# Sixteen-head attention with two kinds of keys: where in a step the maxima and the outputs are turned

## The edit

The outputs of a step are turned in two halves, in the third and fourth slot of the next pass of eight slots, where one turn in the eighth slot stood before, and VectorE normalises them between the two maxima of the fifth slot. The queries are put into bank 7 in the seventh slot, three of the four tiles of maxima are turned in the eighth and the last one in the first slot of the next step. The two stirring matmuls ahead of the queries are gone, and there are five more slots in the loop, which hold no more than the last turn and normalisation.

```diff
-        BODIES = EXPS + EXP_AFTER + 6
+        BODIES = EXPS + EXP_AFTER + 11
...
-                done = s - 1 if r == 4 and s >= 1 else None
+                done = s - 1 if r == 4 and 1 <= s <= STEPS else None
...
                 if k < EXPS:
                     maxima(2 * k)
+                if r == 4 and s >= 2:
+                    output(s - 2)
+                if k < EXPS:
                     maxima(2 * k + 1)
-                if r == 7 and s >= 1:
-                    output(s - 1)
...
-            def turn_maxima(s):
-
-                g, a = divmod(s, 2)
-                stir(7, 2)
-                pe.matmul(ps[:, 7, :], ident_r[:, :], q_max[:, g, :], start=True, stop=False, skip_group_check=True)
-                pe.wait_ge(s_amax, 16 * (s + 1))
-                for qt in range(T):
-                    last = pe.matmul(ps[:, 7, qt * P:(qt + 1) * P], mx[:, a, qt, :], ident_r[:, :],
-                                     start=False, stop=True, skip_group_check=True)
-                last.then_inc(s_mps, 1)
+            def queries_put(s):
+
+                if s >= 3:
+                    pe.wait_ge(s_onrm, s - 2)
+                elif s >= 1:
+                    pe.wait_ge(s_shift, s)
+                else:
+                    pe.wait_ge(s_vaug, 1)
+                pe.matmul(ps[:, 7, :], ident_r[:, :], q_max[:, s // 2, :], start=True, stop=False,
+                          skip_group_check=True)
+
+            def turn_maxima(s, qt):
+
+                pe.wait_ge(s_amax, 16 * s + 4 * (qt + 1))
+                last = pe.matmul(ps[:, 7, qt * P:(qt + 1) * P], mx[:, s % 2, qt, :], ident_r[:, :],
+                                 start=False, stop=True, skip_group_check=True)
+                if qt == T - 1:
+                    last.then_inc(s_mps, 1)
...
-            def turn_output(s):
-
-                pe.wait_ge(s_oT, s + 1)
-                for t in range(T):
+            def turn_output(s, half):
+
+                if half == 0:
+                    pe.wait_ge(s_oT, s + 1)
+                    pe.wait_ge(s_shift, min(s + 3, STEPS))
+                    if s >= 1:
+                        pe.wait_ge(s_onrm, s)
+                for t in (2 * half, 2 * half + 1):
                     last = pe.transpose(ps[:, 7, t * P:(t + 1) * P], oT[:, t * P:(t + 1) * P], ident)
-                last.then_inc(s_ops, 1)
+                if half == 1:
+                    last.then_inc(s_ops, 1)
...
+                if r in (2, 3) and s >= 2:
+                    turn_output(s - 2, r - 2)
+                if r == 6 and s + 1 < STEPS:
+                    queries_put(s + 1)
+                if r == 7 and s + 1 < STEPS:
+                    for qt in range(T - 1):
+                        turn_maxima(s + 1, qt)
                 if r == 0 and 0 <= s < STEPS:
-                    pe.wait_ge(*free)
-                    turn_maxima(s)
-                    free = (s_shift, s + 1)
-                if r == 7 and s >= 1:
-                    pe.wait_ge(*free)
-                    turn_output(s - 1)
-                    free = (s_onrm, s)
+                    turn_maxima(s, T - 1)
```

More of the change, by code:

```diff
@@ L1508, in _ @@
             stir(7, 3)
-            free = (s_vaug, 1)
             for k in range(BODIES):
```

## The computation

```python
def _L1_attn_ref(x, W_Q, W_K, W_V, W_K_prime, W_O, alpha):   # HEADS = 16, HEAD_DIM = 8
    q = _heads(x @ W_Q.T, B, T)
    k = _heads(x @ W_K.T, B, T)
    v = _heads(x @ W_V.T, B, T)
    kp = _heads(x @ W_K_prime.T, B, T)
    attn = softmax(einsum('bhqd,bhkd->bhqk', q, k) / SCALE)
    out_std = einsum('bhqk,bhkd->bhqd', attn, v)
    attn_p = softmax(einsum('bhqd,bhkd->bhqk', q, kp) / SCALE)
    out_p = einsum('bhqk,bhkd->bhqd', attn_p, v)
    out = alpha * out_std + (1.0 - alpha) * out_p
    return out.transpose(0, 2, 1, 3).reshape(B, T, C) @ W_O.T
```

## Where the time went without the edit

| | |
|---|---|
| median of 3 runs | 340.63 us (340.28 to 369.97) |
| the profiled execution | 341.09 us, span 339.6 us on its slowest core |
| TensorE (PE) busy | 287.3 us, 85% |
| VectorE (DVE) busy | 227.5 us, 67% |
| ScalarE (ACT) busy | 177.8 us, 52% |
| maxima, L1035 on VectorE | 81.0 us in 128 |
| exponentials, L688 on ScalarE | 69.5 us in 128 |
| stirring, L1290 on TensorE | 54.8 us in 209 (whole kernel) |

### Profiler output for the unedited kernel

The page is one execution under the profiler, slowest core; times in us unless marked ns, Lnnn a source line. Parts: engine busy times, 40 slices in busy tenths (PEclk is TensorE's granted clock), DMA queues, the critical chain, the costliest instruction groups (busy, mean ns, idle before and its releaser), DMA issues.

```text
span 339.6 us, 6009 instructions; the slowest of 8 cores (337.4 to 339.6 us)
## 1 busy us (share of the span) xinstructions
PE 287.3 (85%) x2221; PEld 159.1 (47%) x2221; DVE 227.5 (67%) x623; ACT 177.8 (52%) x357; POOL 97.4 (29%) x101
## 2 busy tenths in 40 slices
PE   0599999999999999999999988768778776877872
PEld 0385645544444444444443343335557353555741
DVE  3751673365888988988890047988973697897363
ACT  1273032204238887887886713376584357658510
POOL 2442209420070000000000011668641066855110
PEclk9999999999999999999999999999999999999997
DMA  6997000000232000000000000001100010110001
GB/s 143 327 316 274 13 0 3 2 0 2 77 103 54 0 3 2 0 2 0 3 2 0 2 1 0 18 16 30 34 18 2 0 31 0 34 33 15 3 0 32
DMA packets 7085, 13.53 MB, mean 40 GB/s; under 512 B 1952, under 2 KB 3104, under 8 KB 6928
## 3 DMA queue, kind: packets, MB, share of 16 engines
q1 hardware_dynamic: 6624, 12.58, 12.9%
q10 hardware_dynamic: 432, 0.57, 0.6%
HBM read 9.08 MB, written 0.26 MB: 28 GB/s over the span
## 4 chain that ended last, share of the span: by engine, by line
PE 55%; DVE 16%; issue 7%; ACT 7%; DVEq 6%; POOL 3%; DMA 3%; ACTq 0%; POOLq 0%
PE ps L1473 11%; PE ps L1435 8%; PE ps L1290 8%; PE ps L1461 5%; DMA w<-wl 3%; ACT l_p L787 3%; PE ps L1378 2%; PE ps L1297 2%; PE ps L1393 2%; PE ps L1664 2%; DVE ssq L1128 2%; DVEq L1175 2%; DVEq L1129 2%; POOL rn L560 1%; DVE arena L1143 1%
## 5 line engine op out<-in xcount | busy, mean ns | idle before, releaser
L1035 DVE TENSOR_REDUCE mx<-ps 128x1 fp32r<-128x512 f32 x128 | 81.0, 685 | 10.9 <-PE ps L1435 9.6
L688 ACT ACTIVATE arena<-ps 128x512 f32<-128x512 f32 x128 | 69.5, 597 | 15.7 <-PE ps L1461 14.0
L1290 PE MATMUL ps<-calm 128*128 128x512 bf16 x209 | 54.8, 381 | 2.3 <-ACT kT L764 2.3
L1473 PE MATMUL ps<-arena,v_aug 128*32 128x256 f32 x512 | 40.3, 390 | 0.8
L560 POOL TENSOR_TENSOR rn<-ssq,small 128x8 f32<-128x8 f32 x16 | 27.6, 1724 | 21.1 <-DVE ssq L1131 21.1
L1435 PE MATMUL ps<-kk,q_max 32*128 32x512 f32 x128 | 33.0, 495 | 0.0
L1290 PEld LDWEIGHTS ps<-calm 128*128 128x128 bf16 x209 | 18.1, 99 | 29.0 <-issue 8.1
L787 ACT ACTIVATE l_p<-ps,l_nb,l_sc 128x128 f32<-128x128 f32 x64 | 24.1, 460 | 9.1 <-DVE l_nb L1176 9.0
L1566 PE MATMUL ps<-wqkv_sb,hT 128*128 128x512 f32 x48 | 24.7, 613 | 4.1 <-ACT hT L728 2.1
L1461 PE MATMUL ps<-q_exp,kk 32*128 32x512 f32 x128 | 27.6, 411 | 0.0
L522 POOL TENSOR_TENSOR ln_rs<-ln_ve,small 128x2 f32<-128x2 f32 (+1 forms) x10 | 8.2, 824 | 59.9 <-DVE ln_ve L865 32.1
(11 more groups left out here) (241 smaller groups left out, 511.3 us busy)
## 6 DMA issues: line engine op xcount, KB each, us to landing
arena<-x SPq DMA_DIRECT2D x4, 448.0 KB, 11.0
arena<-arena SPq DMA_DIRECT2D x14, 128.0 KB, 2.4
wqkv_sb<-wqkv SPq DMA_DIRECT2D x1, 1536.0 KB, 13.8
kk<-near SPq DMA_DIRECT2D x14, 64.0 KB, 2.1
fw_sb<-fw SPq DMA_DIRECT2D x1, 682.0 KB, 14.9
wa_sb<-ew_a SPq DMA_DIRECT2D x1, 640.0 KB, 8.3
wd_sb<-ew_d SPq DMA_DIRECT2D x1, 640.0 KB, 10.3
arena<-c_rot SPq DMA_DIRECT2D x1, 512.0 KB, 9.4
```

The source lines that it names most:

```text
L688: act.activation(prob[:, w % 3, 2 * jp + i, :], ps[:, exp_bank(m), :], ACT.Exp, scale=HD ** -0.5).then_inc(s_exp, 1)
L1035: dve.tensor_reduce(mx[:, s % 2, qt, c:c + 1], ps[:, 3 + n % 3, :], AX.X, ALU.max, negate=True).then_inc(s_amax, 1)
L1290: pe.matmul(ps[:, bank, :], calm[:, 0:P], calm[:, :], start=True, stop=True)
L1473: last = pe.matmul(ps[32 * j:32 * j + 32, 6, half], v_aug[:, kt, 4 * (s // 2) + j, :], prob[:, w % 3, j, half], start=(kt == 0 and h == 0) ...
```

## Measured

Change in run time: +1.0%.

The kernel after the change takes 344.63 us (median of 4 runs, 343.0 to 345.51) against 340.65 us before: a ratio of 1.0101, with a 95% interval of 1.0076 to 1.0125. The forecast was 338.9 us, with a range of 336.6 to 341.2 us. On a second chip the pair gave 344.26 against 341.0 us, a ratio of 1.0082 (1.005 to 1.0113). The change makes the kernel about 1% slower.

The account below looks back on a forecast made before the run. TensorE, coupled to VectorE through three score banks, was taken to bound the attention steps. Six steps at 0.15 us (0.9 us) plus 0.43 us for each end turn summed to 1.8 us: 340.6 becomes 338.9 us, range 336.6 to 341.2.

Parts of the forecast that it names:

- TensorE, with work for all but 0.13 us of 12: In the attention steps TensorE is almost always occupied, while VectorE is busy 10.70 us of 12; a step lasts 11.98 us.
- The two stirs: Two stirring matmuls removed per attention step, claimed to cost 0.22 us each, the pair 0.43 us of TensorE.
- the rest of the extra work: TensorE's turning of outputs and maxima and putting of queries in an attention step, to be spread over five slots.
- VectorE's hole of 0.94 us: Time VectorE loses per step behind the block where TensorE stirs, puts the queries and turns the maxima; expected to shrink.
- floor: Least time of an attention step: TensorE about 11.55 us (11.98 - 0.43), VectorE 10.98 us.
- 0.61 us of normalisation: VectorE's normalisation, moved between the fifth slot's two maxima; about 0.3 us was estimated to return as a TensorE wait.
- -0.15 us: Predicted gain for each of six attention steps in which maxima and exponentials run together, 0.9 us in all.
- The first and the last turn of maxima: Attention's two ends, where maxima or exponentials are absent; each was to keep its whole 0.43 us gain.
- The drain at the end: End of the attention, claimed to keep its order, the last output still waiting for the same copy; no size given.
- The strongest way to the other side: Whole 0.61 us becomes a wait in six steps against 0.43 saved, plus idle VectorE slots: 342 us; no own chance.

## Looking back

### Why the prediction was wrong

The forecast was 338.9 us, 1.8 us less than before; measured were 344.63 against 340.65 us. The main cause is the splitting: the work of turning outputs and maxima, which TensorE did in two pieces per step, was cut into five, and every entry of such a piece between the score tiles costs about 0.15 us for itself. With the outputs turned early but whole, and the queries and maxima in one block, a step took 11.94 us; with the same work in five pieces 12.40 us, 0.46 us for three entries more, and 3.05 us over the attention (114.6 against 117.65 us).

1. TensorE, with work for all but 0.13 us of 12, was taken to set the pace of the attention steps. Right in what it was used for: without the two stirs ahead of the queries a step fell from 11.98 to 11.64 us, with a third one it rose to 12.20 us. But it was not TensorE alone: behind the turning block VectorE took 14 maxima in 9.07 us without a gap, so in that part of the step it was as full as TensorE.

2. The two stirs were put at 0.43 us a step. The direction was right, the size too high: leaving them out alone gave 0.34 us. The 0.43 us came from matmuls in a longer row of stirs, 0.22 us each, but the removed pair stood at the entry of the block. Where three other stirs stand right ahead, in the first turn of the kernel, leaving the pair out did give 0.43 us. A third stir added 0.22 us. So a stir costs less at the head of the block than in a row of stirs; that the queries then pay a part of it when they come first is the likely reason, but was not tried apart.

3. Spreading the rest of the extra work over five slots was expected to shrink VectorE's hole of 0.94 us, at no price for TensorE, whose floor was put at 11.55 us. This is the step that failed: the price of three more entries stood at nothing in the sum, and the runs showed 0.46 us a step. The turn of outputs took 0.59 us in one piece and 0.37 us in each of two halves. One turn of maxima alone took 0.26 us and three took 0.48 us, so one more adds 0.11 us and the rest, 0.15 us, is the price of coming in at all. Queries and four turns took 0.82 us as one block and 0.44 + 0.48 + 0.26 = 1.18 us in three. VectorE's hole was not closed either, but cut up: in one step after, it waited 0.36, 0.31, 0.45 and 0.49 us in front of its maxima, 1.61 us in sum. The Trainium skill, "TensorEngine Tiling (Array Packing)", section "Tiling Modes", states that changing the tiling mode, not just the tile, drains TensorE. The timelines agree as far as they go: each of these entries puts 128*128 matmuls between weighings (128*32 in the rows) and score tiles (32*128), one change of form more than in a slot without an entry, and the first weights of each entry load only as its matmul starts (for the second half of the outputs at 147.65 and 147.66). That it is the drain, and not the weights by themselves, was not tried apart.

4. Of the 0.61 us of normalisation about 0.3 us were expected to come back as a wait of TensorE. Right, twice over. With the outputs turned and normalised early but nothing split, the step was 0.30 us longer than with them late (11.94 against 11.64). With the normalisation left out of the changed kernel, a step fell by 0.30 us (12.40 to 12.10). Before, TensorE's turning block followed half a microsecond after the normalisation, and VectorE caught up during it; after the change plain score tiles follow, and with three banks the seventh slot's second tile comes 0.40 us late.

5. The sum of a step: -0.34 (stirs) + 0.30 (place) + 0.46 (splitting) = +0.42 us, and 12.40 - 11.98 = 0.42 us. Predicted was -0.15 us; its own terms, 0.43 - 0.30, give -0.13 us, and 340.6 - 1.8 is 338.8 and not 338.9 us. Neither slip matters for the outcome. Four steps, not six, carry the full 0.42 us.

6. The first and the last turn of maxima were to keep their 0.43 us each. With the stirs alone left out the first did (13.28 instead of 13.71 us from the first tile to the last turning matmul), and the last interval between turns gave 0.33 us (11.40 instead of 11.73). In the changed kernel the first turn gained 0.70 us (13.01 us), as the queries and three of its four matmuls come earlier besides, but the last interval grew to 12.17 us. The drain at the end was to keep its order, and it did: the last output waits for the same copy. Yet the stretch behind the last turn grew from 18.6 to 19.75 us, since one more output is turned in it and two are turned in halves. What the first steps no longer hold, which made one of them 11.40 us, comes back there. Over the attention that makes 1.98 us.

7. The forecast carried the gain of the attention straight into the whole time, with nothing changed behind it. That was not so. On the first chip, where two cores took 143.8 and 143.9 us behind the attention and the others 141.0 to 141.7 (before, all 140.8 to 141.4), about 2 us were lost beyond the attention's 2. These two cores show a mean granted clock of 0.978 over the whole kernel, with the clock at 0.5 for about 7 us near 230 us. On the second chip it was about 1.2 us more than the attention's 2, which is not clear of noise there (the interval of the whole difference is 1.7 to 3.9 us). In that comparison 10 of 80 cores after, but 6 of 152 before, were under 0.98. A plain delay does not do this: the kernel before with a third stir, which ends its attention 1.73 us later, took only 2.1 us more. What of the changed kernel brings these falls stays open.

The strongest way to the other side named in the prediction was a full wait of 0.61 us behind the normalisation, 342 us. The time did end there and beyond, but by another way: the wait was 0.30 us, and the price of the entries was not in the list.

### What to carry to other kernels

Where small-row tiles and full-array matmuls share TensorE, count the entries from one kind to the other as well as the columns; here an entry cost 0.15 us, so three entries more (0.46 us a step) cost more than the two filler matmuls that went (0.34 us). Of all orders measured the old one with nothing but these two fillers left out was the best: its step took 11.64 us, its attention 112.83 us against 115.67 us before, and its whole time 357.28 us against 359.33 us, both at the reduced clock; its whole time with all cores at full clock was not measured. Before moving a job of a second engine, look at what the first does next: a normalisation of 0.6 us cost 0.30 us more in the middle of a stream with three banks than shortly ahead of a block of TensorE's own. And price a matmul by the place it stands in, not by the mean of a row of them.

### What the runs showed of the hardware

- Full-array fp32 work (128*128 in the rows) that came in between weighings and 32-row score tiles cost about 0.15 us per entry on top of 0.11 us for each 128x128 matmul, whether it turned outputs (0.59 us for four, 0.37 us for two) or maxima (0.48 us for three, 0.26 us for one).
- Two filler matmuls at the head of such a block cost 0.34 us, a third one 0.22 us, and the pair 0.43 us where three other fillers stood right ahead.
- At a mean granted clock of 0.81 in the attention one maximum on VectorE took 0.68 us, as at full clock. The step there was 13.05 us in the old order without stirs, 13.21 us with the outputs early and whole, and 13.73 us with all five pieces (11.64, 11.94 and 12.40 us at full clock).
- On one core the granted clock was 0.5, the 1.2 GHz level, from 229.3 to 236.1 us; that core took 2.1 us more behind the attention than another of the same run (142.85 against 140.78 us), and the slowest of the eight sets the time. TensorE had waited twice for others just before (0.91 and 0.84 us), but so had two cores of the same run that kept the full clock.
